# A routed feed-forward in two parts of two batches, with packed expert numbers and sums in place

## What was changed

- The rows are sent in two parts of two batches, each with its own regions, counts and tables of tiles. The tiles of the first part need only the first part's sends. Each part has 32 full tiles' worth of rows and up to 8 for part-filled ones: 80 tiles, 40 pairs, where there were 72 and 36.
- GpSimd issues the first 32 sends, then 8 of the second part's, and then alternates: three results sent back for every four sends. The norm scales of batches 2 and 3 are computed between sends of batches 0 and 1.
- VectorE, ScalarE and TensorE route batch by batch in another order (the stats of a batch come one batch ahead of its routing), with two tables of tiles.
- Expert numbers of eight tiles are packed into one 32-bit word; TensorE's queue loads 5 words per part and takes out each number with shifts and a mask, where it loaded 24 numbers at a time. SyncE loads 20 tile addresses at a time, where it loaded 24.
- The results of the first part are loaded and summed during the second part's tiles, and the sums stay in place in `y_tok`, which has a region of its own; the two output buffers are gone.

```diff
@@ -44,15 +44,21 @@
 
 
 
-REGION = B * L + P
-TILES = B * L * TOP // P + E
+
+PHASES = 2
+PB = B // PHASES
+REGION = PB * L + P
+PTILES = PB * L * TOP // P + E
+TILES = PHASES * PTILES
 PAIRS = TILES // 2
 SLOT_ROWS = E * REGION + E * P
 ROW = D + 2
 ID, WT = D, D + 1
-Y_ROWS = B * L * TOP + 2 * E * P
+Y_ROWS = B * L * TOP + PHASES * 2 * E * P
 TB = 16
-LOADS = 24
+LOADS = 20
+PACK = 8
+EARLY_SENDS, COMBINE_FROM = 8, 32
 MASKED = -3.0e38
 EPS = 1e-5
 
...
@@ -402,29 +416,40 @@
                     sp.wait_ge(y_sent[k], 16 * (t // TB))
                 sp.dma_start(hs[:, k, :], slots[ds(row, P), :]).then_inc(tile_loaded[k], 16)
 
-            sp.wait_ge(S["empty_ready"], 1)
-            _, at = nc.values_load_multi_w_load_instructions(
-                empty_at[0:1, :], engines=(mybir.EngineType.SP,), min_val=0, max_val=E * REGION - P)
-            for e in range(E):
-                sp.dma_start(slots[ds(at[e], P), :], empty_rows[e]).then_inc(S["empty_written"], 16)
-            sp.wait_ge(S["table_ready"], 1)
+            def load_results(ph):
+                for t in range(PTILES * (ph + 1) - TB, PTILES * (ph + 1)):
+                    sp.wait_ge(y_sent[t % TB], 16 * (t // TB + 1))
+                y_v = y_dram[0:B * L * TOP, :].rearrange("(i a p k) d -> i p a k d", a=CB, p=P, k=TOP)
+                for i in range(NCH // PHASES * ph, NCH // PHASES * (ph + 1)):
+                    sp.dma_start(y_tok[:, i], y_v[i]).then_inc(y_loaded[i], 16)
+
+            def fill_up(ph):
+                sp.wait_ge(S["empty_ready"], ph + 1)
+                at = nc.values_load_multi_w_load_instructions(
+                    empty_at[0:1, E * ph:E * (ph + 1)], engines=(mybir.EngineType.SP,), min_val=0,
+                    max_val=PHASES * SLOT_ROWS - P)[1]
+                for e in range(E):
+                    sp.dma_start(slots[ds(at[e], P), :], empty_rows[2 * E * ph + e]).then_inc(empty_written[ph], 16)
+
+            fill_up(0)
             for t in range(TILES):
+                if t % PTILES == 0:
+                    sp.wait_ge(S["table_ready"], t // PTILES + 1)
                 if t % LOADS == 0:
-                    at = values_of(row_at, t, SLOT_ROWS - P)
-                if t == 0:
-                    sp.wait_ge(S["empty_written"], 16 * (E + 1))
-                    sp.wait_ge(S["sent"], 16 * B * TOP * NB)
+                    at = values_of(row_at, t, PHASES * SLOT_ROWS - P)
+                if t % PTILES == 0:
+                    sp.wait_ge(empty_written[t // PTILES], 16 * (E + 1))
+                    sp.wait_ge(sent[t // PTILES], 16 * PB * TOP * NB)
                 load_tile(t, at[t % LOADS])
-            for k in range(TB):
-                sp.wait_ge(y_sent[k], 16 * ((TILES - 1 - k) // TB + 1))
-            y_v = y_dram[0:B * L * TOP, :].rearrange("(i a p k) d -> i p a k d", a=CB, p=P, k=TOP)
+                if t == LOADS - 1:
+                    fill_up(1)
+                if t == PTILES + TB + 3:
+                    load_results(0)
+            load_results(1)
             for i in range(NCH):
-                sp.dma_start(y_tok[:, i], y_v[i]).then_inc(y_loaded[i], 16)
-            for i in range(NCH):
-                sp.wait_ge(S[("o_even", "o_odd")[i % 2]], i // 2 + 1)
-                sp.dma_start(out_v[:, CB * i:CB * (i + 1), :], o_sb[:, i % 2]).then_inc(out_written[i % 2], 16)
-            for k in range(2):
-                sp.wait_ge(out_written[k], 16 * (NCH // 2))
+                sp.wait_ge(S["out_ready"], i + 1)
+                sp.dma_start(out_v[:, CB * i:CB * (i + 1), :], y_tok[:, i, :, 0, :]).then_inc(out_written, 16)
+            sp.wait_ge(out_written, 16 * NCH)
 
 
         @block.gpsimd
...
@@ -527,27 +552,43 @@
 
 
             pool.wait_ge(S["emptied"], len(PLACE))
-            for b in range(B):
+            def scales(b):
                 rstd_of(pool, b, B + b + 1)
                 shift_of(pool, B + b)
+
+            def send(b, j, k):
+                nc.gpsimd.indirect_dma_start(
+                    slots, bass.IndirectOffsetOnAxis(ap=slot_of[:, b, k, j:j + 1], axis=0),
+                    pay[:, b, k, j, :], None).then_inc(sent[b // PB], 16)
+
+            def send_back(t):
+                k = t % TB
+                pool.wait_ge(S["y_evac"], t // 2 + 1)
+                nc.gpsimd.indirect_dma_start(
+                    y_dram, bass.IndirectOffsetOnAxis(ap=hs[:, k, ID:ID + 1].bitcast(I32), axis=0),
+                    y_sb[:, k, :], None).then_inc(y_sent[k], 16)
+
             pool.wait_ge(S["ids_set"], 1)
+            back = 0
             for b in range(B):
+                if b == 0:
+                    for c in range(PB):
+                        scales(c)
                 pool.wait_ge(S["slot_ready"], b + 1)
                 pool.wait_ge(S["place_chain"], PLACE_STEPS * (b + 1))
                 for j in range(NB):
                     if j % CB == 0:
                         pool.wait_ge(S["rows_kept"], 2 * b + j // CB + 1)
+                    if b < PB and j == NB // 2 - b:
+                        scales(PB + b)
                     for k in range(TOP):
-                        nc.gpsimd.indirect_dma_start(
-                            slots, bass.IndirectOffsetOnAxis(ap=slot_of[:, b, k, j:j + 1], axis=0),
-                            pay[:, b, k, j, :], None).then_inc(S["sent"], 16)
-
-            for t in range(TILES):
-                k = t % TB
-                pool.wait_ge(S["y_evac"], t // 2 + 1)
-                nc.gpsimd.indirect_dma_start(
-                    y_dram, bass.IndirectOffsetOnAxis(ap=hs[:, k, ID:ID + 1].bitcast(I32), axis=0),
-                    y_sb[:, k, :], None).then_inc(y_sent[k], 16)
+                        send(b, j, k)
+                        n = (b * NB + j) * TOP + k - PB * NB * TOP - EARLY_SENDS
+                        if n >= 0 and n % 4:
+                            send_back(back)
+                            back += 1
+            for t in range(back, TILES):
+                send_back(t)
 
...
 
-            for b in range(3):
+            for b in range(B):
                 evacuate_ctx2(b)
             norm_rows2(0)
-            modulate_h2(0)
-            norm_rows2(1)
-            evacuate_ctx2(3)
-            keep_rows(0)
-            router_exp(0)
-            for b in range(1, B):
+            for b in range(B):
                 modulate_h2(b)
-                if b + 1 < B:
+                if b % 2 == 0:
                     norm_rows2(b + 1)
                 keep_rows(b)
                 router_exp(b)
+                if b % 2 and b + 1 < B:
+                    norm_rows2(b + 1)
             act.wait_ge(S["gb_mm"], 1)
...
                 dve.wait_ge(S["many_ready"], 2 * b + 1)
-                if b:
+                if b % PB:
                     last = nc.vector.tensor_tensor(many_b[:, b, :], many[:, b, :], many_b[:, b - 1, :], ALU.add)
                 else:
...
-                chained(nc.vector.tensor_tensor(passed[:], tile_no[:, :, 0].unsqueeze(2).broadcast_to([1, TILES, E]),
-                                                ends[:].unsqueeze(1).broadcast_to([1, TILES, E]), ALU.is_ge))
-                chained(nc.vector.tensor_tensor(left_out[:], passed[:], skip[:].unsqueeze(1).broadcast_to([1, TILES, E]), ALU.mult))
+                chained(nc.vector.tensor_tensor(passed[:], tile_no[:, :, 0].unsqueeze(2).broadcast_to([1, PTILES, E]),
+                                                ends[:].unsqueeze(1).broadcast_to([1, PTILES, E]), ALU.is_ge))
+                chained(nc.vector.tensor_tensor(left_out[:], passed[:], skip[:].unsqueeze(1).broadcast_to([1, PTILES, E]), ALU.mult))
                 chained(nc.vector.reduce_sum(tile_expert[:], passed[:], axis=X))
                 chained(nc.vector.reduce_sum(tile_row[:], left_out[:], axis=X))
-                nc.vector.tensor_scalar(expert_at[:], tile_expert[:], float(E - 1), float(I), ALU.min, ALU.mult)
-                nc.vector.tensor_tensor(row_at[:], tile_row[:], tile_no[:, :, 1], ALU.add).then_inc(S["table_ready"], 1)
+                chained(nc.vector.tensor_scalar(tile_expert[:], tile_expert[:], float(E - 1), None, ALU.min))
+                words = tile_expert[:].rearrange("p (w n) -> p w n", n=PACK)
+                chained(nc.vector.tensor_tensor(words, words, powers.unsqueeze(1).broadcast_to([1, PTILES // PACK, PACK]), ALU.mult))
+                chained(nc.vector.reduce_sum(packed[:], words, axis=X))
+                n = PTILES // PACK
+                nc.vector.tensor_copy(experts_at[:, n * ph:n * (ph + 1)], packed[:])
+                nc.vector.tensor_tensor(row_at[:, PTILES * ph:PTILES * (ph + 1)], tile_row[:], tile_no[:, :, 1 + ph], ALU.add
+                                        ).then_inc(S["table_ready"], 1)
+                assert step[0] == TABLE_STEPS
 
             dve.wait_ge(S["emptied"], len(PLACE))
             nc.vector.tensor_copy(pay[:, :, :, :, ID].bitcast(I32), row_ids_sb[:].rearrange("p (b k n) -> p b k n", b=B, k=TOP)
```

(191 more changed lines are left out.)

4 lines of the change are left out of this document (2 added, 2 removed).

## The program it belongs to

```
h   = layernorm(x) * (1 + cb) + sb                # x already holds the attention's result
p   = softmax(h @ wg.T);  top 2 of 8, weights divided by their sum
y_e = (silu(h @ w1[e].T) * (h @ w3[e].T)) @ w2[e].T
out = x + gb * sum over the 2 chosen e of weight_e * y_e
```

## Where the time went without the edit

| | us |
|---|---|
| time, median of 3 runs (lowest, highest) | 838.79 (837.8, 840.72) |
| the profiled execution's own time | 841.33 |
| span of the profile | 839.5 |
| busy: TensorE (PE) / VectorE (DVE) / ScalarE (ACT) / GpSimd (POOL) | 646.8 / 576.8 / 471.4 / 309.9 |
| POOL: 64 transfers that write `slots`, 72 that send results back, busy | 63.8 and 69.1 |
| granted TensorE clock, mean | 0.874 |

### One profiled run, no edit

How to read it: one execution, slowest core, us unless ns; L and a number is a source line. 1 busy time by engine, 2 the same in 40 slices (tenths; PEclk the granted TensorE clock), 3 DMA queues, 4 the chain that set the end, 5 groups by cost and what they waited for, 6 DMA issues and landing times.

```text
span 839.5 us, 14538 instructions
## 1 busy us (share of the span) xinstructions
PE 646.8 (77%) x5050; PEld 355.0 (42%) x5050; DVE 576.8 (69%) x1010; ACT 471.4 (56%) x960; POOL 309.9 (37%) x378
## 2 busy tenths in 40 slices
PE   4987799999989999999999999775300097896920
PEld 3553344434434434444444443275300086786820
DVE  5889588897888888888888884077800065563735
ACT  3950577776767767777777777766100054453610
POOL 5790122241232233221322222135777235463630
PEclk9995699998999999999999998998555599897965
DMA  7497601110111011011101100000121212231246
GB/s 239 133 320 229 257 12 41 41 41 3 41 42 26 18 42 41 15 29 43 41 18 27 42 2 2 1 1 26 49 80 54 73 39 78 57 90 42 78 137 191
DMA packets 43003, 57.49 MB, mean 68 GB/s; under 512 B 7458, under 2 KB 30372, under 8 KB 42532
## 3 DMA queue, kind: packets, MB, share of 16 engines
q1 hardware_dynamic: 36544, 44.67, 18.3%
q0 software_dynamic: 4352, 8.99, 3.2%
q10 hardware_dynamic: 2036, 2.90, 1.0%
HBM read 31.83 MB, written 25.25 MB: 68 GB/s over the span
## 4 chain that ended last, share of the span: by engine, by line
PE 55%; DVE 15%; ACT 10%; issue 7%; POOL 6%; DMA 4%; SPq 2%; ACTq 0%; POOLq 0%; DVEq 0%
PE ps L1167 15%; PE ps L1189 14%; DVE neg L835 8%; PE ps L1131 8%; ACT probs L638 5%; POOL slots L541 5%; PE ps L1348 2%; PE ps L1325 2%; PE ps L1327 2%; PE ps L1326 2%; PE ps L1137 1%; SPq L396 1%; PE ps L1152 1%; PE ps L1337 1%; ACT xn L673 1%
## 5 line engine op out<-in xcount | busy, mean ns | idle before, releaser
L638 ACT ACTIVATE probs<-ps 128x512 f32<-128x512 f32 (+2 forms) x640 | 321.5, 554 | 119.0 <-PE ps L1189 111.2
L835 DVE TENSOR_REDUCE neg<-ps 128x2 f32<-128x1024 f32 (+3 forms) x320 | 344.3, 1115 | 56.9 <-PE ps L1131 37.2
L480 POOL TENSOR_SCALAR_AFFINE_SELECT probs<-probs 128x512 f32<-128x512 f32 x128 | 81.6, 637 | 361.2 <-ACT probs L638 361.2
L1189 PE MATMUL ps<-q,k 64*128 64x512 f32 (+3 forms) x768 | 155.9, 429 | 19.0 <-ACT probs L638 13.4
L1167 PE MATMUL ps<-probs,v_unit 128*32 128x512 f32 (+3 forms) x1536 | 168.9, 513 | 0.3 <-POOL probs L480 0.2
L1131 PE MATMUL ps<-k,q 64*128 64x512 f32 (+2 forms) x640 | 128.8, 434 | 11.1 <-DVE neg L835 6.7
L1189 PEld LDWEIGHTS ps<-q,k 64*128 64x128 f32 x768 | 70.2, 189 | 149.6 <-ACT probs L638 130.6
L548 POOL DMA_INDIRECT y_rows<-y_sb,hs x72 | 69.1, 959 | 80.8 <-DVE y_sb L1032 69.2
L1131 PEld LDWEIGHTS ps<-k,q 64*128 64x128 f32 x640 | 63.2, 194 | 55.4 <-DVE neg L835 32.0
L1315 PE MATMUL ps<-identf,hs 128*128 128x128 f32 x72 | 16.0, 309 | 84.0 <-DMA hs<-slots 60.7
L541 POOL DMA_INDIRECT slots<-pay,slot_of x64 | 63.8, 997 | 20.2 <-issue 19.9
(11 more groups left out here) (159 smaller groups left out, 845.7 us busy)
## 6 DMA issues: line engine op xcount, KB each, us to landing
q<-q_split SPq DMA_DIRECT2D x64, 104.0 KB
k<-k_split SPq DMA_DIRECT2D x64, 96.0 KB
hs<-slots SPq DMA_DIRECT2D x72, 65.0 KB, 1.9
q_split<-qk_hi SPq DMA_DIRECT2D x16, 256.0 KB, 3.9
k_split<-qk_hi SPq DMA_DIRECT2D x16, 256.0 KB, 3.8
y_tok<-y_rows SPq DMA_DIRECT2D x8, 512.0 KB, 7.7
x_sb<-in_x SPq DMA_DIRECT2D x4, 512.0 KB, 4.3
q_split<-qk_lo SPq DMA_DIRECT2D x8, 256.0 KB, 3.7
```

The costliest lines, as they stand in the source:

```text
L480: nc.gpsimd.affine_select(out=tile, in_=tile, compare_op=ALU.is_ge, fill=0.0, base=0, pattern=[[0, G], [1, P]], channel_multiplier=-1).the ...
L638: nc.scalar.activation(probs[:, q % BUFS, heads[0]:heads[-1] + 1, off:], ps[:, at % SCORE_RING, 0:len(heads) * (CH - off)].rearrange("p (h ...
L835: nc.vector.tensor_reduce(dst, src, axis=X, op=ALU.max, negate=True).then_inc(S["emptied"], 1)
L1189: last = mm(ps[:, (at + bank) % SCORE_RING, i * w:(i + 1) * w], k_s[k][rows, h % 2, kb * P:(kb + 1) * P], q_s[k][rows, c * CH + off:(c + 1 ...
```

## On the chip

Faster: a run takes 2.9% less time than it did.

The changed kernel takes 815.75 us (median of 4 runs, 809.75 to 816.84) where the kernel before takes 838.44 us; the ratio is 0.971 (95% interval 0.9659 to 0.9761). The time lies in the stated range, 13 us above the stated 803 us: the gain is 23 us, not 36 us.

A forecast was written before the change was run, and what follows sets the result against it. The prediction took GpSimd's serial queue as the bound: first result near 648 us, then 104 transfers in 133 us to 781, plus a tail of 22, makes 803 us, a gain of 36; range 788 to 824.

The forecast's parts named there:

- the overlap of sends and tiles: Tiles start near 630 us, after the first 32 sends end near 620, instead of behind all 64 sends; gain 36 us.
- VectorE's routing: At the start of the tiles near 630 us: VectorE holds them, as it must first route batches 2 and 3.
- The term that was mis-sized: GpSimd's queue from the first result near 648: 24 sends and 80 results, 104 x 1.28 = 133 us, ending at 781.
- the larger of two totals: End of the tiles: GpSimd at 781 us against TensorE near 766, which waits for GpSimd through the 16 buffers.
- The tail: After the last result: 33.5 us before; half its loads and sums kept, 8 and about 4 us less, leaves 21 to 22.
- The step that failed: Tiles of the kernel before: they run at TensorE's pace, 2.93 us a pair.
- the register work of unpacking: TensorE's tiles: this work and the four pairs more stay hidden behind GpSimd's sends and results.
- ramp of 18.6 us: Kernel before: the first result comes 18.6 us after the first tile's transpose; taken as 19 in TensorE's sum.
- The way to a slower kernel: Tile stage: results starved by GpSimd's sends, TensorE's clock stays at 0.50, pairs take twice 2.93 us, end near 905; chance 0.06.

## Looking back

### Why the prediction held in its number and was wrong in its reason

**Main cause.** The kernel is faster because expert numbers of eight tiles now come in one word. With this alone added to the kernel before, the median was 815.73 us, against 815.75 us for the whole change and 838 to 841 us without it; with the packing alone taken out of the changed kernel the median was 827.86 us. The kernel before loaded 24 numbers three times on TensorE's own queue, and the chain of waits shows 7.3, 5.6 and 7.0 us in which TensorE did nothing; one load of 9 words leaves 2.3 us. With the packing alone, the stage of the tiles (from the first transpose to the start of the last result's transfer) fell from 144.7 to 120.8 us: 19.2 us less idle time, and 4.7 us less busy time at a clock of 0.95 instead of 0.88. The gains do not add: without the packing the rest of the change gains 11.6 us (8.2 us in the profiles, counted from the first send), and on top of it nothing. The packing shortens the stage by 17 us in the two-part kernel and by 24 us in the kernel before; that part of the loads hides behind TensorE's waits for tiles is the likely reason, which no run tested apart.

**The two parts, as built, are worth nothing on balance.** The prediction put the whole gain on the overlap of sends and tiles. With the parts taken back and the rest of the change left in, the median was 815.83 us. The two parts bring the first transpose forward by 38.8 us and shorten the tail (what follows the stage) by 8.2 us, and lengthen the stage by 45.0 us (123.3 to 168.3). The profiles, two parts against one, say where this goes:

- TensorE is busy 132.6 us instead of 111.4: four more pairs of 2.93 us make 11.7 of these 21.2 us, and the rest goes with a clock of 0.88 instead of 0.94, as the tiles of the first part come with gaps.
- TensorE is idle 35.7 us instead of 11.9. GpSimd issues the sends and the results from one queue, 1.26 us each. In the two-part kernel it starts 46 of them without a gap from 647 to 704.8 us, so the last send starts 118.2 us after the first where it was 87.8, and the second part's first tile is loaded at 713.6 us (behind 6.6 us in which SyncE reads 20 addresses), 47 us later than the first tile of all in the one-part kernel (666.4). By then TensorE has done 360 of its 800 matmuls, the work of 18 pairs, worth 52.7 us: some 5.5 us won. The four extra pairs take 11.7, so the stage ends 6.2 us later (797.8 against 791.6 us), and the tail's 8.2 us pay for that.
- Smaller costs elsewhere were tested: with SyncE's fill-up moved, its addresses read by tens and the early sums put behind the last tile, the stage fell to 162.8 us and the median to 807.98 us, 7.9 us under the one-part kernel. That GpSimd's queue makes the rest is read from the traces, and no run with a freer queue tested it.

The Trainium skill, page "GPSIMD Engine Reference", section "Key points", says that GpSimd is the only option for indirect DMAs; the trace agrees as far as it goes, as all 144 indirect transfers of the changed kernel stand in GpSimd's queue, at 0.96 us each; no run here issues one elsewhere.

**The steps that held.** The tiles were to start near 630 us and the first result was to come near 648: 629.5 and 647.1 us. The first tile waited for its sends, which ended at 624.9 us and not near 620; VectorE's routing, named as the holder, held the second pair by 3.6 us. That GpSimd would pace the stage held for its first half. A rival theory, that SyncE's serial work starves TensorE, failed for its largest piece: with SyncE's fill-up out of the way the stage stayed at 168.8 us.

**The term that was mis-sized.** GpSimd was to owe 104 transfers in 133 us from the first result on, without a wait. It owed 102, as ten sends of the second part and not eight go ahead of the first result, and it took from 647.1 to 798.8 us, 152 us. The prediction took the larger of two totals, GpSimd's and TensorE's, but each sets the pace for a part of the stage and the times add: 56 transfers without a gap to 717.5 us, then TensorE's pace, as its second half begins only at 716 us, and 46 results take 81 us instead of 58. About 4 us of that are the first part's sums on VectorE between the pairs: put behind the last tile, they shortened the stage to 164.4 us and left the tail at 17.7. The tail was put at 21 to 22 us and measured 17.4.

**The step that failed.** The prediction said that the tiles of the kernel before run at TensorE's pace, counted only the register work of unpacking, and put the removal of the number loads at nothing. But 36 pairs of 2.93 us make 105.5 us, and with the packing alone the first result was sent 14.1 us after the first transpose: 120 us in sum, and 120.8 measured. The kernel before took 144.7 us. Of the missing 25 us 24 went with the loads, as stalls and as time at the lower clock after them, and nothing in the sum accounted for them. The row that the prediction took for the first tile's transpose, at 671.75 us, hid one of them. It is the second pair's; the first pair's comes ahead of the first load:

```profile
662.89 0.67 PE ps L1315 x2
...
664.43 7.32 issue
671.75 0.66 PE ps L1315 x2
```

The result that it paired with that row, at 690.30 us, is the fourth pair's, so its ramp of 18.6 us is near the true 19.0 (662.9 to 681.9) by chance. The last result starts at 807.6 us and not at 805, and the tail was 31.9 us where the prediction had 33.5.

**Luck in the number.** The time fell into the range, 23 us of gain against 36 forecast, because an uncounted gain of 24 us stood in for an overlap that earned nothing on balance.

**Two small parts that cancel.** The sums in place go with a tail of 25.6 us (one part) where it was 32.0 (packing alone). In the same pair of kernels two scale computations move between the sends and the order of routing is new, and the time from first send to first transpose grows from 87.4 to 92.9 us; which of the two does it was not separated. The first send is 1.6 us later and the stage 2.5 us longer.

**The way to a slower kernel.** The prediction feared that the clock would stay at 0.5 in the tile stage; its mean is 0.88, with 0.50 in the first 10 us (629.5 to 639.5) and 0.53 from 670 to 680 us, after a gap.

### What to carry to other kernels

Multiply the pace of a stage by its steps and compare with the stage's own length; what is missing (here 25 us of 145) has to be found in the chain before anything is overlapped with that stage. Register loads on the queue of the busy engine stop it, so few packed words and some shifts are better than many numbers. Work that is overlapped comes back as length when both halves go through one queue: count that queue's entries ahead of the second part's first tile, and count the padding that splitting adds.

### What the runs showed of the hardware

- Loading numbers into registers of TensorE's queue costs about 0.3 us each: 24 numbers 7.32 us, 9 words 2.31 us of stall. The load instruction is the smaller part: a TENSOR_LOAD of 24 numbers takes 1.66 us and one of 9 words 1.04 us, and then each number has a FUSED_REGOPS of 0.146 us and a SEQ_ASSERT of 0.018 us. On SyncE's queue 20 addresses take 6.6 us (707.0 to 713.6), 1.26 us of it the TENSOR_LOAD. Whether the instructions per number can be left out was not tried. The Trainium skill, page "Runtime: NRT & Kernel Launch", section "Instruction fetch mechanics", gives about 0.2 us a register for a TENSOR_LOAD; here one of 24 numbers from on-chip memory took 1.66 us, 0.07 us a number, so the measurement here is lower.
- The shifts and masks on the words cost no visible time: pairs stay at 2.93 to 2.96 us.
- A stall costs more than its length: without the stalls the same 720 matmuls took 110.3 us instead of 115.0, at a granted clock of 0.95 instead of 0.88.
